# A decoder layer on one core: softmax sums applied in the output stage, and eight key tiles of 13 turned by DMA

**Trace summary.** How to read it: one execution, slowest core, us unless ns; L and a number is a source line. 1 busy time by engine, 2 the same in 40 slices (tenths; PEclk the granted TensorE clock), 3 DMA queues, 4 the chain that set the end, 5 groups by cost and what they waited for, 6 DMA issues and landing times.

```text
span 2423.7 us, 46343 instructions
## 1 busy us (share of the span) xinstructions
PE 2368.8 (98%) x12414; PEld 1658.5 (68%) x12414; DVE 1854.5 (77%) x3219; ACT 1594.4 (66%) x3248; POOL 1462.8 (60%) x1365
## 2 busy tenths in 40 slices
PE   9999999999999999999999999999999999999998
PEld 8878888888888887555555555555555555556887
DVE  5899999996865446777888878888788887786544
ACT  3187787787652556777777777777777777776321
POOL 0077877877640236777777777777777777773000
PEclk9999999999999999999999999999999999999999
DMA  6334433433464446888888888888888888879432
GB/s 233 118 102 120 130 101 115 130 108 109 126 203 141 142 142 201 198 178 193 187 198 184 197 183 205 192 183 198 187 196 183 198 183 197 189 157 252 142 109 66
DMA packets 749054, 398.44 MB, mean 164 GB/s; under 512 B 493264, under 2 KB 696144, under 8 KB 748976
## 3 DMA queue, kind: packets, MB, share of 16 engines
q1 hardware_dynamic: 748976, 397.52, 64.2%
HBM read 183.85 MB, written 96.11 MB: 116 GB/s over the span
## 4 chain that ended last, share of the span: by engine, by line
PE 35%; SPq 32%; issue 13%; POOL 8%; DMA 8%; ACT 3%; DVE 1%; POOLq 0%; ACTq 0%; DVEq 0%
SPq L2197 19%; PE banks L206 10%; PE banks L208 10%; PE banks L207 10%; DMA inverse_sums<-p_invT 6%; SPq L2204 3%; PE banks L1137 3%; SPq L2168 2%; POOL v_sb L830 2%; SPq L2215 2%; POOL rstd L810 1%; ACT k_sb L914 1%; ACT square L904 1%; SPq L2209 1%; POOL s_lo L827 1%
## 5 line engine op out<-in xcount | busy, mean ns | idle before, releaser
L2529 DVE TENSOR_TENSOR pT_lo<-banks,pT_hi 128x512 f16<-128x512 f32 (+1 forms) x384 | 257.7, 685 | 193.7 <-ACT pT_hi L2448 193.4
L1058 DVE TENSOR_SCALAR_CACHE_REDUCE flags<-abs_s,thr 128x1376 bf16<-128x1376 f32 x256 | 403.7, 1643 | 1.1
L206 PE MATMUL banks<-k_hi,q_hi 128*128 128x416 f16 (+1 forms) x1024 | 340.5, 333 | 1.1 <-DVE t_half L2489 1.1
L208 PE MATMUL banks<-k_hi,q_lo 128*128 128x416 f16 (+1 forms) x1024 | 340.5, 332 | 0.0
L207 PE MATMUL banks<-k_lo,q_hi 128*128 128x416 f16 (+1 forms) x1024 | 340.5, 332 | 0.0
L2448 ACT CAST pT_hi<-banks 128x512 f16<-128x512 f32 x384 | 212.4, 586 | 146.5 <-PE banks L2596 145.7
L2489 DVE CUSTOM_DVE_ANT_0 p_odd<-banks,minus_mask,guard_scalars 128x832 f32<-128x832 f32 x256 | 266.1, 1077 | 0.0
L2489 DVE CUSTOM_DVE_ANT_0 p_even<-banks,minus_mask,guard_scalars 128x832 f32<-128x832 f32 x256 | 266.0, 1076 | 0.0
L2419 ACT ACTIVATE p_even<-p_even,t_min 128x1601 f32<-128x1601 f32 x128 | 209.6, 1638 | 4.2 <-DVE t_min L2493 1.3
L2419 ACT ACTIVATE p_odd<-p_odd,t_min 128x1601 f32<-128x1601 f32 x128 | 209.5, 1637 | 1.3 <-DVE t_min L2493 0.4
L914 ACT ACTIVATE k_sb<-banks,rstd 128x128 f32<-128x128 f32 x392 | 106.7, 384 | 111.5 <-POOL rstd L810 111.5
(11 more groups left out here) (286 smaller groups left out, 6546.2 us busy)
## 6 DMA issues: line engine op xcount, KB each, us to landing
raw<-keys SPq DMA_DIRECT2D x32, 800.5 KB, 4.4
keys<-kT_sb SPq DMA_DIRECT2D x50, 512.0 KB, 4.7
values<-v_sb SPq DMA_DIRECT2D x50, 512.0 KB, 3.0
raw<-values SPq DMA_DIRECT2D x32, 768.0 KB
queries<-qT_sb SPq DMA_DIRECT2D x64, 256.0 KB, 2.6
raw<-queries SPq DMA_DIRECT2D x32, 512.0 KB, 5.1
r_sb<-query_roots SPq DMA_DIRECT2D x32, 512.0 KB, 6.5
inv_b<-inverse_sums SPq DMA_DIRECT2D x64, 256.0 KB, 3.5
```

Of the source, the lines that this page charges most:

```text
L206: pe.matmul(out, a_hi, b_hi, start=start, stop=False)
L208: return pe.matmul(out, a_lo, b_hi, start=False, stop=stop)
L1058: bits.done(dve.tensor_scalar(flags[:, tt % 2], abs_s[:, tt], thr[:, tt:tt + 1].bitcast(F32), 0.0, ALU.is_lt, ALU.add, accum_out=out[:, tt ...
L2529: dve.tensor_tensor(pT_lo[r, m % RING], t_bank(m)[r], pT_hi[r, m % RING], ALU.subtract).then_inc(pT_lo_done, 1)
```

**Old kernel.**

| what | before |
|---|---|
| time, median of 3 runs (lowest to highest) | 2425.08 us (2423.5 to 2425.87) |
| the profiled execution's own time; its span | 2425.47 us; 2423.7 us |
| PE, DVE, ACT, POOL busy, share of the span | 98%, 77%, 66%, 60% |
| attention, 1300 to 2200 us: DMA busy share | 83.1% on the one queue |
| there: ACT waits for DMA before the halves of odd row tiles | 96.0 us in 44 waits |
| whole run: VectorE waits for the broadcast inverse sums; PE waits for VectorE to take the unit's result | 14.3 us in 27; 25.4 us in 45 |
| whole run: SyncE's transposing DMAs | 512, median 1.233 us to issue, 3.0 us to landing |
| there: SyncE waits for the stored inverse sums | 24.9 us in 22 waits |
| output stage, 2290 to 2330 us: PE, DVE, ACT busy; DMA share, GB/s | 40.00, 18.98, 9.37 us; 0.38, 119 |

**Computes.**

```python
q = rmsnorm((x @ Wq.T) per head, q_norm_w)                  # 32 heads of 128
k, v = rmsnorm((ctx @ Wk.T) per head, k_norm_w), (ctx @ Wv.T) per head   # 8 heads, each for 4 query heads
probs = softmax(q @ k^T / sqrt(128) + mask)                 # 256 x 1601 for every batch and head
out = (probs @ v).reshape(b, 256, 4096) @ Wo.T
x = layernorm(x + out)
# then the experts: top-1 route of 8, rank 16, and x = layernorm(x + expert)
```

**Modification.** Attention: eight key tiles instead of seven go through the transposing DMA, so each half is 128x1024 and TensorE turns five tiles per unit instead of six (none at position eight; the bank of a turned tile now goes by its number in the unit). The high half of row tile three is copied by ScalarE at position eleven, behind that position's cast, instead of at eight. The result is taken out with the one scale `v_up`; SyncE still stores the inverse sums but no longer loads them back. `o_sb` moves to the space of the output stage's own tiles. Output stage: for every step SyncE loads the inverse sums of its four heads, broadcast over the partitions (256 KB, in two buffers), and `o_raw` is multiplied by them in place, by GpSimd for the first three steps and by VectorE for the rest; VectorE waits for all stores of the attention before its first step. The store of a finished row tile is issued two slots later, except for the last two.

```diff
...
     RING = 4
     BODY = 4
     TRIPS = UNITS // BODY
-    ND = 7
+    ND = 8
     NP = NT - ND
     DW = ND * P
-    P_AT = (0, 1, 2, 5, 8, 11)
-    P_TILES = (7, 8, 9, 12, 10, 11)
+    P_AT = (0, 1, 2, 5, 8)
+    P_TILES = (8, 9, 10, 12, 11)
     TAIL_AT = P_TILES.index(NT - 1)
     D_AT = [pos for pos in range(NT) if pos not in P_AT]
     AT = {0: 1, 3: 2, 6: 3, 9: 0}
-    TURN_AT = {2: 3, 5: 4, 8: 5, 10: 0, 11: 1, 12: 2}
-    assert NP * BODY % RING == 0 and NP * BODY % TB == 0 and KP == NT * P and len(P_AT) == NP
+    TURN_AT = {2: 3, 5: 4, 10: 0, 11: 1, 12: 2}
+    EXP_AT = {2: 1, 5: 2, 8: 3}
+    HI_AT = {2: 1, 11: 3}
+    FREES_BANK = (NP - TB, NP - TB, NP, TB, TB)
+    assert NP * BODY % RING == 0 and NP == 5 and TB == 3 and KP == NT * P and len(P_AT) == NP
     ends = [0, KP, KP + NT * HD, KP + NT * HD + 2 * QW]
     k_raw, v_raw = (raw[:, a:b] for a, b in zip(ends[:2], ends[1:3]))
...
     pT_lo = chip.at("pT_lo", [P, RING, QW], 15744, F16)
     halves = [chip.at(f"halves{s}", [P, 2 * DW], 44160 + DW * s, F16) for s in range(2)]
     pT_dma = [chip.at(f"pT_dma{s}", [P, 2 * ND, QW], place, F16) for s, place in enumerate((46976, 16768))]
-    o_sb = chip.at("o_sb", [P, 2, QW], 51456)
-    inv_b = chip.at("inv_b", [P, QW], 50560)
+    o_sb = chip.at("o_sb", [P, 2, QW], 20864)
     t_min = chip.small("t_min", [P, 2 * QT])
     t_half = chip.small("t_half", [P, 2, 2 * QT])
     p_sum = chip.small("p_sum", [P, 2 * QT])
...
     p_invT = chip.small("p_invT", [P, 32])
     low_rows = chip.small("low_rows", [P, 2])
-    def t_bank(m):
-
-        return psum[:, SB + m % TB, :]
+    def t_bank(n):
+
+        return psum[:, SB + n % TB, :]
     mask_in, k_in, q_in, v_in = (sem(name) for name in ("consts_in", "k_in", "q_in", "v_in"))
     scaled, v_scaled = sem("q_scaled"), sem("down_done")
...
     tail_done = sem("p_done_a")
     hi_pool, hi_act, lo_dve, lo_pool = sem("h_done"), sem("hT_hi_done"), sem("hT_lo_done"), sem("hT_done")
     turned = [sem(f"pd_in{s}") for s in range(2)]
-    inv_out, inv_in = sem("x_in0"), sem("x_in1")
+    inv_out = sem("x_in0")
     pT_done, pT_lo_done = sem("pT_done"), sem("pT_lo_done")
     pT_hi_act = sem("pT_hi_act")
     pv_done = sem("pv_done")
...
             wait_apart(sp, inv_done, done(2 * unit(i, u) + 1), sp_passed)
             for r in range(P // 32):
                 sp.dma_start(iS[unit(i, u), :, 32 * r:32 * (r + 1)], p_invT[32 * r:32 * r + QT, :]).then_inc(inv_out, 16)
-
-        def load_inverse(i, u):
-            wait_apart(sp, inv_out, inv_landed(4 * unit(i, u) + 3), sp_passed)
-            wait_apart(sp, o_done, done(unit(i, u) - 1), sp_passed)
-            sp.dma_start(inv_b[:], iS[unit(i, u)].rearrange("j q -> (j q)").partition_broadcast(P)).then_inc(inv_in, 16)
         def store_o(i, u):
             wait_apart(sp, o_done, done(unit(i, u)), sp_passed)
...
                 store_inverse(i, u)
             if pos == 5 and after:
                 turn_halves(sp, i, u + 1, 1)
-            if pos == 6:
-                load_inverse(i, u)
             if last_trip(i) and (u, pos) == (1, 6):
                 sp.wait_ge(kq_lo, done(len(KQ) * ITEMS - 1))
                 sp.wait_ge(v_lo_done, done(V_PARTS * ITEMS - 1))
...
             m, step = NP * u + n, turn_step(i, u, n)
             act.wait_ge(pT_done, done(step))
             act.wait_ge(pv_done, done(pv_before(i, u, n)))
-            act.copy(pT_hi[:, m % RING], t_bank(m)).then_inc(pT_hi_act, 1)
+            act.copy(pT_hi[:, m % RING], t_bank(n)).then_inc(pT_hi_act, 1)
             if n == TAIL_AT:
                 for k, (to, at) in enumerate(((slice(96, 128), slice(32, 64)), (slice(96, 97), slice(64, 65)))):
                     act.wait_ge(pT_hi_act, done(scalar_step(i, u, n) + k))
...
             after = exists(i, u + 1)
             if pos in TURN_AT and exists(i, turn(u, pos)[0]):
                 split_p(i, *turn(u, pos))
-            if pos in (2, 5, 8) and after:
-                exp(act, i, u + 1, TURN_AT[pos] - 2)
+            if pos in EXP_AT and after:
+                exp(act, i, u + 1, EXP_AT[pos])
             if pos == NT - 1 and exists(i, u + 2):
                 exp(act, i, u + 2, 0)
-            if pos in (2, 8) and after:
-                halves_hi_act(act, i, u + 1, TURN_AT[pos] - 2)
+            if pos in HI_AT and after:
+                halves_hi_act(act, i, u + 1, HI_AT[pos])
             if pos == 0 and splits_kq(i, u):
                 split_kq_hi(act, *kq_item(i, u), 0)
                 split_kq_hi(act, *kq_item(i, u), 1)
...
             m, step = NP * u + n, turn_step(i, u, n)
             dve.wait_ge(pT_hi_act, done(scalar_step(i, u, n)))
             r = slice(0, 96 if n == TAIL_AT else P)
-            dve.tensor_tensor(pT_lo[r, m % RING], t_bank(m)[r], pT_hi[r, m % RING], ALU.subtract).then_inc(pT_lo_done, 1)
+            dve.tensor_tensor(pT_lo[r, m % RING], t_bank(n)[r], pT_hi[r, m % RING], ALU.subtract).then_inc(pT_lo_done, 1)
         def invert(i, u):
             n = QT * (u % 2)
...
             dve.transpose(p_invT[:], p_inv[:]).then_inc(inv_done, 1)
         def take_o(i, u):
-            dve.wait_ge(inv_in, inv_landed(unit(i, u)))
             dve.wait_ge(o_out[u % 2], landed(BODY * i + u // 2 * 2 - 1))
             wait_apart(dve, pv_done, done(pv_step(i, u, NT - 1)), dve_passed)
-            dve.scalar_tensor_tensor(o_sb[:, u % 2], o_bank(i, u), guards.v_up, inv_b[:], ALU.mult, ALU.mult
-                                     ).then_inc(o_done, 1)
+            dve.tensor_scalar(o_sb[:, u % 2], o_bank(i, u), guards.v_up, None, ALU.mult).then_inc(o_done, 1)
         def position(i, u, pos):
             after = exists(i, u + 1)
...
     def tensor(pe):
         def transpose_p(i, u, n):
-            m, step, kt = NP * u + n, turn_step(i, u, n), P_TILES[n]
+            step, kt = turn_step(i, u, n), P_TILES[n]
             if n == 0:
                 pe.wait_ge(e_done, done(tile(i, u, QT - 1)))
             if n == TAIL_AT:
                 pe.wait_ge(tail_done, done(tile(i, u, QT - 1)))
-            pe.wait_ge(pT_lo_done, done(step - TB))
+            pe.wait_ge(pT_lo_done, done(step - FREES_BANK[n]))
             for j in range(QT):
-                last = pe.transpose(t_bank(m)[:, P * j:P * (j + 1)], p_sb[u % 2][:, j, P * kt:P * (kt + 1)], ident)
+                last = pe.transpose(t_bank(n)[:, P * j:P * (j + 1)], p_sb[u % 2][:, j, P * kt:P * (kt + 1)], ident)
             last.then_inc(pT_done, 1)
         def weigh_values(i, u, pos):
...
         eng.wait_ge(chip.sem(f"o_out{s}"), landed(B * H // 2 - 1))
 
-def output_and_experts(chip, oS, x1S, WoT, AT, routeT, BwT, out):
+def wait_inverses_stored(eng, chip, units):
+
+    eng.wait_ge(chip.sem("x_in0"), landed(TT + 4 * units - 1))
+
+
+def output_and_experts(chip, oS, iS, x1S, WoT, AT, routeT, BwT, out):
 
...
     LEAD = RING - 1
     EARLY = {(-2, 6): 0, (-1, 3): 1, (-1, 6): 2}
     EARLY_LOADS = (2, 6, 10)
+    EARLY_SCALED = {(-2, 4): 0, (-2, 8): 1, (-1, 1): 2}
+    AHEAD_O = LEAD + 2
+    IR = 2
     w_raw = raw[:, 0:WR * 2 * D].rearrange("p (r h n) -> p r h n", r=WR, h=2)
+    inv_b = chip.at("inv_b", [P, IR, W], 51072)
     o_raw = raw[:, WR * 2 * D:WR * 2 * D + OR * W].rearrange("p (r n) -> p r n", r=OR)
     QUAD_AT = (AT_C, AT_C + 8 * D, AT_ABS, AT_ABS + 8 * D, AT_ABS + 16 * D, 25088, 25088 + 8 * D, 25088 + 16 * D)
     w_hi = [chip.at(f"wo_hi{c}", [P, 4, D], QUAD_AT[c], F32R) for c in range(QUADS)]
...
     w_in = [sem(f"wo_in{s}") for s in range(WR)]
     o_in = [sem(f"o_in{s}") for s in range(OR)]
+    inv_in, o_scaled = [sem(f"kvw_in{6 + s}") for s in range(IR)], sem("kvw_hi_done")
+    SCALED_BEFORE = 8 + 2 * PRODUCTS + 2
     x1_in, expert_loaded, consts = [sem(f"x1_in{s}") for s in range(2)], sem("consts_in"), sem("ident_done")
     w_hi_done, w_lo_done = sem("wo_hi_done"), sem("wo_lo_done")
     o_hi_done, o_lo_done = sem("o_hi_done"), sem("o_lo_done")
...
         t, c = tile(n)
         sp.dma_start(o_raw[:, n % OR], oS[t // 2 * QUADS + c, t % 2]).then_inc(o_in[n % OR], 16)
+    def load_inverse(sp, n):
+        t, c = tile(n)
+        if n >= IR:
+            sp.wait_ge(o_scaled, SCALED_BEFORE + n - IR + 1)
+        item = t // 2 * QUADS + c
+        sp.dma_start(inv_b[:, n % IR].rearrange("p (u h q) -> p u h q", u=2, h=2),
+                     iS[2 * item:2 * item + 2].rearrange("u (h t) q -> t u h q", t=2)[t % 2].partition_broadcast(P)
+                     ).then_inc(inv_in[n % IR], 16)
+
     def load_x1(sp, t):
         sp.dma_start(x1_sb[:, t % 2], x1S[t * P:(t + 1) * P, :]).then_inc(x1_in[t % 2], 16)
...
         if (u, pos) in FIRST_AT:
             load_w(sp, FIRST_AT[u, pos])
             load_o(sp, FIRST_AT[u, pos])
-        if (u, pos) == (3, 0):
+            load_inverse(sp, FIRST_AT[u, pos])
+        if (u, pos) == (3, 1):
             load_o(sp, WR)
+            load_inverse(sp, WR)
     def load_ahead(sp, n):
         if n + WR < JOINT:
...
         if n + OR < STEPS:
```

(20 more changed lines are left out.)

**Estimate beforehand.** The prediction took TensorE, 98% busy, to bound the attention, with SyncE's issues close behind. It summed 2425 - 36 + 3 + 6 = 2398 us and predicted 2399 us, with a range of 2382 to 2422 us.

**After the run.** Run time stayed within half a per cent, up by 0.37%.

The changed kernel takes 2435.19 us (median of 8 runs) where the kernel before takes 2425.65 us in the same comparison: a ratio of 1.0037, with a 95% interval of 1.0028 to 1.0046. By that ratio it is 9 us slower. (One of the eight runs, at 3014.85 us with a mean granted clock of 0.745, is left out of the ratio.) The profiled execution took 2433.57 us and has a span of 2430.4 us.

A forecast was written before the change was run, and what follows sets the result against it.

The forecast's parts named there:

- the turn that left TensorE: Attention, TensorE: one turned key tile less per unit saves 0.43 us, or 28 us over 64 units.
- halves of row tile three that land just late for TensorE's third position: Attention: these halves, now written later, land just late for position three; 3 us lost.
- waiting for VectorE to take results out: Attention, TensorE: 8 of 25.4 us saved, as the operation awaits no broadcast sums and reads one tensor less.
- room for longer issues: Attention, SyncE: the dropped load frees 0.74 us and the wait for stored sums goes, 24.9 us in 22 waits.
- longer issues on SyncE: Attention: with eight tiles each transposing issue grows by an estimated 0.15 us, or 1.2 us per unit.
- load, multiply and split close within two steps of 2.72 us: Output stage: with 2.7 us landings, the loop sometimes misses in the first 16 steps and VectorE begins later; 6 us lost.
- My strongest way to the other side: Whole kernel: SyncE's issues bind, attention gains nothing, output loop 0.2 us late per step; about 2438 us; slower given 0.13.

**Why the prediction was wrong.**

I forecast 2399 us (the sum gave 2398), faster by 26 us; the kernel became 9 us slower. The main cause is that the output stage lost 20.6 us, for which I had put 6, while the attention gained only 13.5 us, for which I had put 33: the turn that left TensorE, which I priced at 28 us, shortened nothing.

The price of a turn was read rightly: 0.43 us on TensorE. The step that failed was to count it as gained over 64 units because TensorE is 98% busy. TensorE's work per unit did fall from 18.9 to 18.5 us, but units take 18.39 and about 20.0 us in turn, 19.23 in the mean. With the inverse sums moved and seven tiles kept, the 63 units between the first result taken out and the first matmul of the output stage took 1204.4 us, and with the eighth tile added as well 1213.5. With the copy of row tile three held at position eight, the eighth tile alone made them 25.2 us longer. It adds work to a chain that was nearly as long as TensorE's unit: ScalarE's copy of a row tile's high half, GpSimd's low half (1.89 to 2.14 us), the transposing DMA (landing in 3.2 us instead of 3.0), the buffer that it frees for the next copy, and behind it in GpSimd's order the last columns and the next unit's first half. Leaving out the eighth tile's part of GpSimd's work, or that of the DMAs, brought the ratio to the kernel before from 1.0037 to 0.9971 and 0.9960, and the 63 units to 1203.5 and 1202.9 us. So the loss of the eighth tile is shown to lie in that work and those DMAs; that they act as one chain is read from a timeline, and no run gained the turn's 28 us.

I put 3 us on halves of row tile three that land just late for TensorE's third position. That wait came, with 14.8 us over the whole run where the kernel before had 2.8.

Of TensorE's 25.4 us of waiting for VectorE to take results out, I counted 8 us as saved, by the end of the wait for the broadcast sums and by an operation that reads one tensor less. The operation stayed the same (0.747 to 0.742 us). The wait went nearly whole: with the sums moved and all six turns kept, 5.2 us of the 25.4 were left, and the attention was 22.6 us shorter. SyncE had also stood in its order until the stored sums landed, before it could issue the next transposing DMAs (24.9 us in 22 waits from 1300 to 2200 us, 40.3 us in 31 over the whole run). I had this wait in front of me and counted it only as room for longer issues. With the sums moved alone ScalarE waited less for the DMAs before its halves (70.3 us from 1300 to 2180 us, 96.0 before); how much of the 22.6 us is SyncE's order and how much VectorE's wait was not tested apart.

I feared longer issues on SyncE: 1.2 us per unit. Their median went from 1.233 to 1.245 us, and issues that follow each other directly from 1.34 to 1.36 us apart. That term was wrong, though with the broadcast loads kept the eight-tile part did choke: broadcast sums late by 78.9 us in 37 waits, the kernel about 40 us slower.

In the output stage the mechanism was named and mis-sized. I asked whether load, multiply and split close within two steps of 2.72 us, but judged it by the landing of 2.7 us from the quiet later part. In the first 16 steps, where weights are loaded, landings took 4.6 us already before, and VectorE splits weights too (1.22 us a step). There the loop takes 7.27 us for two steps instead of 5.44. Besides, VectorE's wait for the last stores left TensorE idle for 5.23 us and then at the lower clock (granted 0.50) for some 3 us. Without the multiply, at the same traffic, the first 16 steps took 48.0 us instead of 64.7 and the kernel was 0.43% faster than before instead of 0.37% slower. How much of this is the loop and how much the wait was not tested apart; an estimate from the trace is some 12 us (13 steps at 0.92 us) and 5 to 7 us. The first gap hangs on the multiply too, at least in part: without it SyncE came to the last stores 0.84 us behind the last result instead of 4.18, and the gap was 0.80 us.

My strongest way to the other side came near the time, with 2438 us, by luck: it had the attention gain nothing, through SyncE's issue time, and the output loop 0.2 us late in all 64 steps. The attention did gain 13.5 us, and the output stage lost some 19 us in its first 16 steps and about 1 us behind them.

**What to carry to other kernels.**

What is taken off an engine that is 98% busy is lost again as soon as a chain through the other engines is as long as its cycle: before moving work off it, add up that chain over one round, with the buffers that close it, and compare it with the new floor, not the old one. Read the landing of a load in the very stretch in which the new dependence will stand, as the same 256 KB took 2.7 us in a quiet stretch and 4.6 us beside the weights. A small load in an in-order issuing queue is to be priced by what waits for it and what stands behind its own wait, not by its own issue.

**What the runs showed of the hardware.**

The issue of a transposing DMA hardly differs between these two widths: 1.233 us for 128x896 and 1.245 us for 128x1024 in fp16, with landings of 3.0 and 3.2 us. VectorE's move of 128x512 fp32 out of a bank took 0.742 us with one scalar and 0.747 us with a scalar and a second tensor. Without the multiply, when the same loads were asked for faster, landings of 256 KB took 6.1 us (2220 to 2255 us) instead of 4.5 (2215 to 2250 us in the changed kernel), while the rate in these stretches was 341 GB/s instead of 263: the longer landing went with a higher rate, and cost little where no multiply waited for it (2.7 us more than before the change, over 16 steps). The Trainium skill ("DMA: Bandwidth & Descriptors", section "Rules for kernel authors") advises to issue a DMA early and to wait for it late; the traces agree, as the kernel whose wait came later lost less with the longer landing (48.0 us for the first 16 steps instead of 64.7).
